# A second graph stage with one exponential a head, two heads to a matmul pass, and bf16 row parts

## What was changed

ScalarE copies the spread row of the lower logit to SBUF, VectorE takes the larger of the two logits, and ScalarE makes one exponential of it in place. The rows to be spread are split into bf16 parts, turned once for all heads, and spread by a 0/1 matrix (`pick_head`) in two bf16 matmuls instead of five in f32. Two heads are aggregated into the two halves of 64 output partitions, and turned and copied together. `head_max(5)` is split around the message norm, and the spreads of heads 6 and 7 are moved ahead of a product each. The mixing norm's gain is applied on VectorE, its bias and the residual by GpSimd before the stage.

```diff
+            act.wait_ge(S["su_turned"], 1)
+            act.activation(su_rows, bank(4)[0:3 * HEADS, :], ACT.Copy).then_inc(S["su_rows"], 1)
...
-            def first_exponentials(h):
...
-                for i in range(NT):
-                    ins = act.activation(head_prob[h % 2][:, i, :], gps[:, 0:NP], ACT.Exp, bias=su[:, i, h:h + 1])
...
-            def second_exponentials(h):
...
+            def keep_low(h):
                 act.wait_ge(S["hr2_filled"], h + 1)
...
+                act.activation(low_row[h % 2], bank(4), ACT.Copy).then_inc(S["low_kept"], 1)
+
+            def head_exponentials(h):
+                for i in range(NT):
+                    act.wait_ge(S["logit_ready"], NT * h + i + 1)
+                    p1 = head_prob[h % 4][:, i, :]
+                    act.activation(p1, p1, ACT.Exp, bias=su2[:, i, h:h + 1]).then_inc(S["exp_ready"], 1)
+
+            def keep_pair(p):
+                act.wait_ge(S["hagg_filled"], p + 1)
...
+            for h in range(1, HEADS):
+                keep_low(h)
+                head_exponentials(h)
+                if h % 2 == 0:
+                    keep_pair(h // 2 - 1)
+            keep_pair(HEADS // 2 - 1)
...
-            link(normalise(message, normed, stats_taken=True))
+            link(normalise(message, normed, stats_taken=True, between=lambda: head_max(5, 0, 2)))
             dve.sem_inc(S["norm_ready"], 1)
+            head_max(5, 2, 3)
             normT_half(att_T[:, 0, :], col("m_g1", 0, 0), col("m_b1", 0, 0))
-            for h in range(5, HEADS):
+            head_max(5, 3, NT)
+            for h in range(6, HEADS):
                 head_max(h)
...
+            def head_logits(h):
+
+                dve.wait_ge(S["hr1_filled"], h + 1)
+                dve.wait_ge(S["low_kept"], h + 1)
...
+                for i in range(NT):
+                    ins = dve.scalar_tensor_tensor(out=head_prob[h % 4][:, i, :], in0=gps[:, 0:NP], scalar=su8[:, i, h:h + 1],
+                                                   in1=low_row[h % 2], op0=ALU.add, op1=ALU.max)
+                    ins.then_inc(S["logit_ready"], 1)
...
+            head_logits(0)
+            dve.wait_ge(S["down_kept"], 1)
...
+            head_logits(1)
...
+            head_counted(0)
+            for h in range(2, HEADS):
+                head_logits(h)
+                head_counted(h - 1)
+                if h % 2 and h >= 3:
+                    keep_pair(h // 2 - 1)
+            head_counted(HEADS - 1)
+            keep_pair(HEADS // 2 - 1)
...
-            turn_norm(normed, warm=8)
+            turn_norm(normed, warm=14)
...
+            def head_aggregate(p):
...
                 for s in range(NT):
-                    pe.wait_ge(S["prob_ready"], NT * (GAT + h) + s + 1)
+                    pe.wait_ge(S["prob_ready"], NT * (GAT + 2 * p + 1) + s + 1)
                     for c, n in ((0, 512), (512, P)):
-                        ins = pe.matmul(mps[0:DH + 1, c:c + n], xh[:, s, h, :], head_prob[h % 2][:, s, c:c + n],
-                                        start=(s == 0), stop=(s == NT - 1))
+                        for u in range(2):
+                            h = 2 * p + u
+                            at = (s * HEADS + h) * (DH + 1)
+                            ins = pe.matmul(mps[64 * u:64 * (u + 1), c:c + n], xh_flat[:, at:at + 64], head_prob[h % 4][:, s, c:c + n],
+                                            start=(s == 0), stop=(s == NT - 1), tile_position=(0, 64 * u))
...
+            head_shifts(1)
+            for p in range(HEADS // 2):
+                if p + 1 < HEADS // 2:
+                    head_shifts(2 * p + 2)
+                head_aggregate(p)
+                if p + 1 < HEADS // 2:
+                    head_shifts(2 * p + 3)
+                head_turn(p)
             moe(1, E1, H1)
```

More of the change, by code:

```diff
@@ L195, in build @@
         hm_ = sb("hm_", [P, NT, HEADS])
-        hs1 = sb("hs1", [P, NT, HEADS])
-        hs2 = sb("hs2", [P, NT, HEADS])
+        hs = sb("hs", [P, 2, NT, HEADS])
+        su8 = sb("su8", [P, NT, HEADS])
+        ident_b = sb("ident_b", [P, P], BF16)
+        su_parts = sb("su_parts", [P, NT, 3, HEADS], BF16)
+        hs_parts = sb("hs_parts", [P, NT, 2, 4, HEADS], BF16)
+        rest = sb("rest", [P, 2, NT, HEADS])
         flat = lambda ap: ap.rearrange("p a b -> p (a b)")
@@ L216, in build @@
         comb_T = row1
-        head_T = k_exp[0:DH + 1, 0, :]
+        head_T = k_exp[:, 0, :]
+        low_row = [row1[:], k_exp[:, 1, :]]
+        su_rows = flat(gat_in[:])[0:3 * HEADS, 0:NP // 2].bitcast(BF16)
+        hs_rows = flat(gat_in[:])[0:8 * HEADS, NP // 2:NP].bitcast(BF16)
+        pick_head = flat(gat_h[:])[0:8 * HEADS, 0:2 * HEADS * P // 2].bitcast(BF16).rearrange("p (u h n) -> p u h n", u=2, h=HEADS)
         x_chunk = flat(q_T[:])[:, 0:D]
@@ L224, in build @@
         picked = [a[:, 0:2 * NT * D].rearrange("p (s t d) -> p s t d", s=2, t=NT) for a in x_all]
-        head_prob = [arena[:, 0:NT, :], arena[:, NT:2 * NT, :]]
-        head_prob2 = arena[:, 2 * NT:3 * NT, :]
+        head_prob = [arena[:, 0:NT, :], arena[:, 2 * NT:3 * NT, :], arena[:, NT:2 * NT, :], no_edge]
         hidden2 = arena[:, NT:NT + 4, :]
         heads = lambda ap: ap[:, 0:NT * HEADS * (DH + 1)].rearrange("p (t h c) -> p t h c", t=NT, h=HEADS)
-        xh = heads(gat_w[:].rearrange("p l k d -> p (l k d)"))
+        xh_flat = gat_w[:].rearrange("p l k d -> p (l k d)")
+        xh = heads(xh_flat)
         head_sum = heads(mix_w)
@@ L283, in build @@
                  "comb_ready combT_filled combT_kept moe_bias_filled out_ready dve_step act_step pool_step "
-                 "uv_filled uv_ready hrow_filled hmax_done hshift_ready hr1_filled hr2_filled hr1_used xh_ready prob2_taken "
-                 "down_kept mix1_normed mix1_added hagg_filled hagg_kept hT_filled hT_kept qk_min qk_exp qk_ready qk_filled num_filled "
+                 "uv_filled uv_ready pick_ready su_turned su_rows hs_turned hs_rows hrow_filled hmax_done hshift_ready hr1_filled hr2_filled low_kept logit_ready xh_ready prob2_taken "
+                 "down_kept mix1_base hagg_filled hagg_kept hT_filled hT_kept qk_min qk_exp qk_ready qk_filled num_filled "
                  "num_kept moe_bias_kept "
@@ L433, in _ @@
                                     pattern=[[DH, P // DH], [0, DH]], channel_multiplier=-1))
+            pool.tensor_copy(ident_b[:], ident[:])
+            pool.memset(hs_parts[:], 0.0)
             pool.memset(gat_h[:, :, D:D + 1], 1.0)
@@ L484, in exchange @@
                                                 None).then_inc(S["scattered"], 16)
+                if m == 0:
+                    link(pool.memset(pick_head, 0.0))
+                    for u in range(3):
+                        ins = pool.affine_select(out=pick_head, in_=pick_head, compare_op=ALU.not_equal, fill=1.0, base=-u * HEADS,
+                                                 pattern=[[-4 * HEADS, 2], [-1, HEADS], [0, P]], channel_multiplier=1)
+                        if u < 2:
+                            link(ins)
+                    ins.then_inc(S["pick_ready"], 1)
                 if m == 1:
@@ L502, in _ @@
             pool.tensor_copy(xh[:, :, :, 0:DH], xn_tok[:].rearrange("p t (c h) -> p t h c", h=HEADS)).then_inc(S["xh_ready"], 1)
+            link(pool.tensor_tensor(x_mix[:], x_mix[:], xn_tok[:], ALU.add))
+            pool.tensor_tensor(x_mix[:], x_mix[:], row("m_b2", 0)[:, None, :].broadcast_to([P, NT, D]), ALU.add)\
+                .then_inc(S["mix1_base"], 1)
             for _ in range(2):
@@ L505, in _ @@
                 norm(nth)
[L507 to L511, removed]
             nth += 1
@@ L717, in _ @@
             normT_half(nth, att_T[:, 1, :], col("m_g1", 0, 1), col("m_b1", 0, 1))
-            def first_exponentials(h):
[L720 to L724, removed]
-                for i in range(NT):
-                    ins = act.activation(head_prob[h % 2][:, i, :], gps[:, 0:NP], ACT.Exp, bias=su[:, i, h:h + 1])
-                ins.then_inc(S["hr1_used"], 1)
-            def second_exponentials(h):
-                act.wait_ge(S["hr2_filled"], h + 1)
-                for i in range(NT):
-                    if h:
-                        act.wait_ge(S["prob2_taken"], NT * (GAT + h - 1) + i + 1)
-                    act.activation(head_prob2[:, i, :], bank(4), ACT.Exp, bias=su2[:, i, h:h + 1]).then_inc(S["exp_ready"], 1)
+            def keep_low(h):
+                act.wait_ge(S["hr2_filled"], h + 1)
+                if h >= 2:
+                    act.wait_ge(S["logit_ready"], NT * (h - 1))
+                act.activation(low_row[h % 2], bank(4), ACT.Copy).then_inc(S["low_kept"], 1)
+            def head_exponentials(h):
+                for i in range(NT):
+                    act.wait_ge(S["logit_ready"], NT * h + i + 1)
[3 more added lines that the diff above has]
+                act.wait_ge(S["hagg_filled"], p + 1)
+                if p:
+                    act.wait_ge(S["hT_filled"], p)
```

(128 more changed lines are left out.)

## The program it belongs to

```python
# graph part of layer 1 (x is the normed input)
s_u = x @ W_u.T + b_u
s_v = x @ W_v.T
e = s_u[src] + s_v[dst]
e = jnp.where(e >= 0, e, 0.2 * e)
m = jax.ops.segment_max(e, dst, num_segments=n_nodes)
e_exp = jnp.exp(e - m[dst])
denom = jax.ops.segment_sum(e_exp, dst, num_segments=n_nodes)
probs = e_exp / denom[dst]
xh = x.reshape(n_nodes, head_dim, num_heads)
msg = xh[src] * probs[:, None, :]
out = jax.ops.segment_sum(msg, dst, num_segments=n_nodes)
...
# mixing part of layer 1, its end
msg = _layernorm(msg, g1, b1)
h = jnp.concatenate([x, msg], axis=-1) @ W1
h = jax.nn.relu(h) @ W2
msg = _layernorm(h, g2, b2)
return x + msg
```

## Where the time went without the edit

| what | before |
|---|---|
| time, median of 3 (lowest to highest) | 962.27 us (960.8 to 963.59) |
| profiled execution: its time, its span | 963.1 us, 961.4 us |
| mean granted TensorE clock | 0.911 |
| TensorE busy | 784.2 us, 82% of the span |
| VectorE busy | 473.4 us, 49% |
| ScalarE busy | 293.4 us, 31% |
| GpSimd busy | 131.6 us, 14% |
| stretch 745 to 755 us: TensorE, VectorE, GpSimd busy | 5.45, 10.00, 9.76 us |
| the four GpSimd passes on `normed` (lines 508 to 511) | 17.4, 3.3, 3.2, 3.3 us |

### One profiled run, no edit

The page is one execution under the profiler, slowest core; times in us unless marked ns, Lnnn a source line. Parts: engine busy times, 40 slices in busy tenths (PEclk is TensorE's granted clock), DMA queues, the critical chain, the costliest instruction groups (busy, mean ns, idle before and its releaser), DMA issues.

```text
span 961.4 us, 13290 instructions
## 1 busy us (share of the span) xinstructions
PE 784.2 (82%) x4097; PEld 578.9 (60%) x4097; DVE 473.4 (49%) x1240; ACT 293.4 (31%) x594; POOL 131.6 (14%) x119
## 2 busy tenths in 40 slices
PE   4876888998999799889749899477899797389980
PEld 3433446786687658756529799356565354179870
DVE  4898772436244525530412222359658985323334
ACT  1566444413342333311102122001038580023320
POOL 4000001010101101031040000320007400400004
PEclk9999899999999999999759999789899798589995
DMA  9900000000200210030233525320002000187612
GB/s 349 343 0 0 0 16 29 1 1 10 122 1 1 88 44 1 1 132 1 88 133 119 186 104 197 116 103 1 0 1 89 1 1 0 56 273 262 216 34 82
DMA packets 31795, 76.87 MB, mean 80 GB/s; under 512 B 2937, under 2 KB 22146, under 8 KB 27778
## 3 DMA queue, kind: packets, MB, share of 16 engines
q1 hardware_dynamic: 29826, 70.99, 20.8%
q0 software_dynamic: 1920, 5.25, 1.7%
HBM read 61.17 MB, written 15.06 MB: 79 GB/s over the span
## 4 chain that ended last, share of the span: by engine, by line
PE 61%; DVE 19%; issue 6%; POOL 5%; DMA 4%; ACT 3%; DVEq 1%; ACTq 1%; SPq 0%; POOLq 0%
PE mps L1274 33%; PE gps L1574 8%; PE gps L1274 6%; PE mps L1657 3%; PE gps L1345 2%; PE gps L1309 2%; DVE arena L1146 2%; POOL expert_in L483 2%; DVE arena L904 2%; PE mps L1286 2%; DVE graph L861 1%; DVE arena L908 1%; DMA graph<-expert_in 1%; PE mps L1280 1%; DVE normed L779 1%
## 5 line engine op out<-in xcount | busy, mean ns | idle before, releaser
L1274 PE MATMUL mps<-q_T,ff_w 128*128 128x128 f32 x800 | 102.6, 288 | 5.0 <-issue 3.5
L1274 PEld LDWEIGHTS mps<-q_T,ff_w 128*128 128x128 f32 x800 | 99.9, 203 | 11.2 <-issue 10.2
L1574 PE MATMUL gps<-ff_w,att_T 128*128 128x256 f32 x400 | 92.6, 380 | 0.0
L904 DVE TENSOR_TENSOR arena<-arena 128x640 f32<-128x640 f32 x55 | 52.3, 963 | 75.8 <-ACT arena L603 64.8
L1274 PE MATMUL mps<-normed_T,ff_w 128*128 128x512 f32 (+1 forms) x288 | 82.5, 442 | 5.1 <-DVE normed_T L790 4.1
L1274 PE MATMUL mps<-ff_w,arena 128*128 128x256 f32 x360 | 79.0, 381 | 4.3 <-ACT arena L538 4.3
L1574 PEld LDWEIGHTS gps<-ff_w,att_T 128*128 128x128 f32 x400 | 73.5, 191 | 8.6
L1345 PE MATMUL gps<-graph 128*128 128x512 bf16 x352 | 66.4, 322 | 13.6 <-DVE graph L861 9.1
L1274 PEld LDWEIGHTS mps<-ff_w,arena 128*128 128x128 f32 x360 | 68.1, 190 | 14.2 <-ACT arena L538 5.3
L695 ACT ACTIVATE att_T<-mps,moe_b 128x128 f32<-128x128 f32 x100 | 33.5, 365 | 125.9 <-PE mps L1274 125.8
L1286 PE MATMUL mps<-zero_b 128*128 128x512 bf16 x132 | 36.0, 431 | 41.9 <-DMA expert_in<-normed,slot_i 24.9
(11 more groups left out here) (300 smaller groups left out, 1193.6 us busy)
## 6 DMA issues: line engine op xcount, KB each, us to landing
ff_w<-in_moe_w SPq DMA_DIRECT2D x16, 1024.0 KB, 6.9
ff_w<-in_moe_w SPq DMA_DIRECT2D x32, 512.0 KB, 4.6
ff_w<-in_ff_w SPq DMA_DIRECT2D x8, 1024.0 KB, 10.9
expert_out<-arena SPq DMA_DIRECT2D x36, 128.0 KB, 1.7
mix_w<-in_mix_w SPq DMA_DIRECT2D x4, 1024.0 KB, 4.8
expert_in<-arena SPq DMA_DIRECT2D x1, 3456.0 KB, 25.4
expert_out<-arena SPq DMA_DIRECT2D x1, 3456.0 KB, 30.0
graph<-expert_in SPq DMA_DIRECT2D x1, 2432.0 KB, 11.1
```

The source lines that it names most:

```text
L904: dve.tensor_tensor(p1[:, i, :], p1[:, i, :], p2(i), ALU.max).then_inc(S["prob2_taken"], 1)
L1274: ins = pe.matmul(out[:, c:c + w], lhsT, rhs[:, c:c + w], start=(n == 0), stop=(n == len(pairs) - 1))
L1574: ins = pe.matmul(gps[:, 512:512 + D], hid_chunk[:, j, :], wd[:, j, :], start=(j == 0), stop=(j == J - 1))
```

## On the chip

Run time went up by 1.3%.

The changed kernel took 974.9 us (median of 4, 971.59 to 976.81) against 962.28 us: the ratio is 1.0128, with a 95% interval of 1.0097 to 1.0159. It is 12.6 us slower.

What follows compares the result with a forecast made beforehand. It took VectorE's passes, and its standstills behind TensorE's pair aggregations, to bound the heads: +15 us behind the second layer's copy less 7.5 us ahead, about +7, leaning to 968 us for possible non-overlap; range 957 to 987 us.

Steps and rivals of the forecast that it cites:

- VectorE keeps ten passes a head and becomes the engine that paces the heads: Heads behind the copy of the second layer's sums: VectorE needs 7.4 us a head, 15.2 us a pair with its copy.
- VectorE stands still while a pair is aggregated, its row spread and copied; 4 us at full clock, 6.5 us with the clock down: Rows of heads 3, 5, 7 issue after a pair's aggregation: VectorE idles about 4 us a pair, 6.5 us taken.
- The two halves of the array work at the same time: Pair aggregation: halves run side by side in 5.5 us at full clock; not overlapping, three chances in ten, near +20 us.
- Only half of head 0 is done before the second layer ends: Second graph stage: only half of head 0 is done before the second layer ends; no separate size given.
- From the copy of the second layer's sums to the last head's sums 90 us instead of 75.35: Heads of the second graph stage: 90 us counted against 75.35 us before, about +15 us.
- Ahead of that copy 7.5 us are gained, by shorter spreads, a maximum in the norm's wait and a shorter first product: Before 723.62 us: spreads shrink to a few tenths, one maximum moves, dummies may shorten the 6.98 us product; 7.5 us off.

## Looking back

### Why the prediction was right on the side, and short in the size

The main cause of the slowdown is TensorE's program order. In the changed kernel the rows of heads 3, 5 and 7 stand behind the aggregation of the pair before, the aggregation can begin only with the second head's first finished tile, and VectorE, which has the most work there, has nothing to do until aggregation, spread and copy are through. That costs 19.6 us in three standstills, and from the first statistics pass on the second layer's sums to the last head's sums the changed kernel takes 91.2 us where 75.3 us were taken before. With the rows spread ahead of the aggregation, and ScalarE's copy of the pair's sums put behind the exponentials, and nothing else changed, the standstills shrank to 0.9 us in all, that stretch to 72.3 us, and the kernel took 955.95 us, against 974.9 us as changed and 962.28 us before. So the new formulation as such is a gain, of 0.8%; the order of its instructions made it a loss of 1.3%.

- *VectorE keeps ten passes a head and becomes the engine that paces the heads.* Right. It was busy 65.3 of the 91.2 us, and with the rows spread first it worked, but for some 1 us, all the time until the last aggregation. The estimate of 7.4 us a head was a little low: the logit passes, which read PSUM, took 4.05 us for five instead of 3.7.
- *VectorE stands still while a pair is aggregated, its row spread and copied; 4 us at full clock, 6.5 us with the clock down.* Right, with both numbers: 6.87, 5.79 and 6.95 us were measured, and 4.22 to 4.57 us where dummy products ahead of the aggregations kept the granted clock at 1.00 in them. With these dummies the kernel took 968.68 us: the low clock makes a third of the standstills, and is not the cause of them.
- *The two halves of the array work at the same time.* This was held to be seven chances in ten, and it is so: 40 matmuls in 5.61 us at full clock, where 20 had taken 5.52 us for one head.
- *Only half of head 0 is done before the second layer ends.* Right, and worth about its 3.75 us: with those five passes moved back ahead of the layer's end the stretch took 87.0 us instead of 91.2, and the kernel 971.54 us.
- *From the copy of the second layer's sums to the last head's sums 90 us instead of 75.35.* 91.2 us were measured.
- *Ahead of that copy 7.5 us are gained, by shorter spreads, a maximum in the norm's wait and a shorter first product.* This is the term that was mis-sized: 4.0 us were measured, from the turn of layer 1's norm to the first statistics pass, and 1.6 and 4.2 us in two further runs with the same instructions there. The gain lies behind the start of the second layer's first product, where the last spreads are: from there to the statistics it took 32.2 us instead of 36.4. Up to that start nothing was gained (52.3 us from the turn of layer 1's norm, 52.1 before), and the product itself took 6.94 us after 6.98. The dummies lasted 2.97 us instead of 1.89, but TensorE still stood idle 1.56 and 2.08 us between them and the product, before 2.57 and 1.02, and the product's first matmuls ran at a granted clock of 0.50 as before. The second idle time grew because the row of head 6 was moved ahead of that product and waits for the last maxima of head 5.

The prediction's own sum, 962.3 and 14.65 less 7.5, gives 969.4 us, and it named 968. The measured 974.9 us lay inside the range and 6.9 us above the 968: 3.5 us of it are the gain that did not come, 1.2 us the 91.2 in place of 90, 1.4 us the step from 969.4 to 968, and the rest is within what equal instructions vary.

One gain behind the copy is hidden in the loss. Before, GpSimd applied the mixing norm's gain and bias while VectorE worked on the heads, and four of VectorE's passes took 13.4 us instead of 2.9; the prediction did not name this. Two of them, with the GpSimd passes beside them, in the kernel before, in order of time:

```profile
750.17 3.17 POOL L510 TENSOR_TENSOR normed<-normed,gat_out 128x1280 f32<-128x1280 f32 x1
...
750.70 3.33 DVE L908 SCALAR_TENSOR_TENSOR arena<-arena,graph 128x640 f32<-128x640 f32 x1
...
753.42 3.35 POOL L511 TENSOR_TENSOR normed<-normed,x_mix 128x1280 f32<-128x1280 f32 x1
753.95 3.50 DVE L904 TENSOR_TENSOR arena<-arena 128x640 f32<-128x640 f32 x1
```

Passes of this form take 0.82 us otherwise; here each ends some 0.7 us after the GpSimd pass that began ahead of it. The changed kernel does the gain on VectorE and the rest on GpSimd before the stage, and its counted passes are all 3.75 us for five. The Trainium skill, "SBUF — State Buffer", Summary: rules for kernel authors, says that of a VectorE operation with two SBUF inputs and a GpSimd operation that reads SBUF the one that starts second is blocked until the first has finished; these rows agree. How much of the old 75.3 us this was on the chain was not isolated by a run.

### What to carry to other kernels

Where engines run in program order, look at what stands behind a long operation in the queue of the engine that is not the bottleneck. A small operation that feeds the bottleneck belongs ahead of a long one that has to wait for it, as soon as its buffer is free. Work that is cut on one engine shows as a gain only if the others then overlap; the sign to look for is two engines whose busy stretches take turns.

### What the runs showed of the hardware that was not expected

Two f32 matmuls with 64 weight columns each, at the two halves of the array, cost no more than one: 5.61 us for 40 at a granted clock of 1.00, against 5.52 us for 20. This had been held likely, not sure.

In the run with the rows first, the last aggregation began 2.69 us after TensorE's last work with its first 128x512 matmuls at 0.59 to 0.64 us, at a granted clock of 1.00 (2.4 GHz), and about 1.1 us later, in the midst of work, they took 1.06 us, at a granted clock near the lower level (0.52):

```profile
784.97 0.61 PE L1744 MATMUL mps<-arena,gat_w 128*64 128x512 f32 x1 [2.69 <-DVE graph L1269]
...
786.06 0.93 PE L1744 MATMUL mps<-arena,gat_w 128*64 128x512 f32 x1
...
786.79 1.06 PE L1744 MATMUL mps<-arena,gat_w 128*64 128x512 f32 x1
```

So the granted clock can fall after an idle time is over, and not only in it.
